# Top-k token selection rewritten: logits by token from the search's tile, a shorter step chain, gates between the lists, lists of two experts in column tiles

**Trace summary.** The page is one execution under the profiler, slowest core; times in us unless marked ns, Lnnn a source line. Parts: engine busy times, 40 slices in busy tenths (PEclk is TensorE's granted clock), DMA queues, the critical chain, the costliest instruction groups (busy, mean ns, idle before and its releaser), DMA issues. The chain is left out here.

```text
span 4004.8 us, 56465 instructions
## 1 busy us (share of the span) xinstructions
PE 3661.8 (91%) x20457; PEld 2508.7 (63%) x20457; DVE 2291.9 (57%) x5022; ACT 1476.8 (37%) x2763; POOL 658.8 (16%) x852
## 2 busy tenths in 40 slices
PE   4899999999999999999999716799999999999995
PEld 3555555555555555555555306688888888888884
DVE  2576665765665666656657376344544444445456
ACT  1243443443444434434434302333333333333335
POOL 2022121121121221211211200011111111111113
PEclk7999999999999999999999855899999999999997
DMA  5134233233433351433233200433444333334458
GB/s 164 43 106 133 60 96 117 50 105 101 107 81 88 88 143 49 107 106 74 82 101 75 75 0 6 145 117 121 124 128 123 119 117 116 121 117 128 123 167 307
DMA packets 188919, 423.54 MB, mean 106 GB/s; under 512 B 39840, under 2 KB 42912, under 8 KB 180512
## 3 DMA queue, kind: packets, MB, share of 16 engines
q1 hardware_dynamic: 162032, 367.97, 29.9%
q0 software_dynamic: 14400, 35.14, 4.4%
q10 hardware_dynamic: 12288, 17.83, 1.5%
HBM read 246.75 MB, written 72.38 MB: 80 GB/s over the span
## 5 line engine op out<-in xcount | busy, mean ns | idle before, releaser
L795 ACT ACTIVATE probs<-scores_t 128x512 f32<-128x512 f32 (+3 forms) x1536 | 662.3, 497 | 618.3 <-PE scores_t L665 564.9
L1717 PE MATMUL m_ps_h<-m_tokens_t,m_w_parts 128*128 128x512 f32 x3072 | 740.6, 391 | 1.6 <-DVE m_tokens_t L1599 1.6
L1717 PE MATMUL m_ps_y<-m_w_parts,m_hidden_parts 128*128 128x512 f32 x3072 | 737.4, 390 | 0.6
L1717 PEld LDWEIGHTS m_ps_y<-m_w_parts,m_hidden_parts 128*128 128x128 f32 x3072 | 575.4, 188 | 125.8 <-issue 6.2
L1717 PEld LDWEIGHTS m_ps_h<-m_tokens_t,m_w_parts 128*128 128x128 f32 x3072 | 576.1, 188 | 120.3 <-issue 2.0
L851 DVE CUSTOM_DVE_ANT_0 shared_banks<-shared_banks,mask_q_rows 128x128 f32<-128x128 f32 (+3 forms) x1024 | 478.9, 514 | 252.5 <-PE shared_banks L622 247.3
L622 PE MATMUL shared_banks<-k_operands,q_operands 96*128 96x512 f32 (+3 forms) x1536 | 501.9, 385 | 42.5 <-DVE max_slots L851 17.9
L665 PE MATMUL scores_t<-q_operands,k_operands 128*128 128x512 f32 (+3 forms) x1536 | 489.2, 376 | 35.1 <-ACT probs L795 27.0
L622 PEld LDWEIGHTS shared_banks<-k_operands,q_operands 96*128 96x128 f32 x1536 | 280.0, 191 | 302.1 <-issue 115.3
L1535 ACT ACTIVATE m_hidden<-m_ps_h,m_b 128x512 f32<-128x512 f32 x256 | 176.6, 690 | 792.1 <-PE m_ps_h L1717 779.0
L528 POOL TENSOR_SCALAR_AFFINE_SELECT probs<-probs 128x256 f32<-128x256 f32 x512 | 219.9, 432 | 1374.7 <-ACT probs L795 1373.9
(11 more groups left out here) (218 smaller groups left out, 3211.9 us busy)
## 6 DMA issues: line engine op xcount, KB each, us to landing
m_w_raw<-in_w1T SPq DMA_DIRECT2D x64, 1024.0 KB, 5.2
m_w_raw<-in_w2T SPq DMA_DIRECT2D x64, 1024.0 KB, 7.5
q_operands<-natural SPq DMA_DIRECT2D x384, 128.0 KB, 2.5
k_operands<-natural SPq DMA_DIRECT2D x384, 128.0 KB, 2.5
wqk_group<-scratch_wqk SPq DMA_DIRECT2D x32, 1024.0 KB, 6.0
natural<-in_xT SPq DMA_DIRECT2D x8, 2048.0 KB, 9.5
x_residual<-in_x ACTq DMA_DIRECT2D x64, 256.0 KB, 2.9
scratch_x<-probs SPq DMA_DIRECT2D x64, 256.0 KB, 2.2
```

Source lines behind the costliest of these rows:

```text
L795: act.activation(probs[:, slot_of(k, h // 2), h % 2, c0:HALF], st[:, (HG * k + h) % SCORE_BANKS, c0:HALF], ACT.Exp, scale=SCALE).then_inc( ...
L1717: mm = pe.matmul(bank, a, b, start=(first and n == 0), stop=(final and n == len(pairs) - 1))
```

**Timings so far.**

| what | us |
|---|---|
| kernel, median of three | 4001.27 |
| profiled execution: its time, and the span in the trace | 4006.51, 4004.8 |
| last attention work on VectorE ends | 2279.2 |
| selection's first transfer is issued | 2286.94 |
| transfer of `s_x` (512 KB), issue to landing | 5.7 |
| transfer of `s_logits` (512 KB), issue to landing | 9.7 |
| first count of the search starts | 2311.92 |
| end of the search's last step | 2412.4 |
| gates on VectorE, start and end | 2432.88, 2438.1 |
| transfer of the gates to the table, issue to landing | 8.6 |
| first and last matmul of the lists | 2440.6, 2503.7 |
| experts' first transfer is issued | 2506.58 |

**Task.**

```python
x = layernorm(x + attention(x))
xf = x.reshape(8192, 512)
xn = xf / sqrt(mean(xf * xf) + 1e-5) * norm_weight
logits = xn @ router_weight.T + router_bias        # 8192 x 16
probs = softmax(logits)
_, idx = top_k(logits.T, 512)                      # per expert, over tokens
xe = xn[idx]
y = gelu(xe @ fc1.T + b1) @ fc2.T + b2             # per expert
gates = take_along_axis(probs.T, idx, axis=1)
out = scatter_add(y * gates) / scatter_add(gates)  # where a token was taken
x = layernorm(x + out)
```

**Modification.**

- The token-major logits are turned from the tile that the search uses (`s_x`, eight transposes of 128 x 128), not from a second load (64 transposes of 16 x 128). The reduction and the subtraction on them move behind the search, ScalarE's exponential with them.
- A step of the search builds its candidates in two operations from the number of candidates kept, where it had a comparison, three predicated copies and an OR. The first step counts one candidate and not three. The loops are unrolled, also those of the lists.
- Constants are made in another order, some on GpSimd or between the search's steps.
- The gates are computed in four pieces between the lists, and stored after the sixth of eight pairs.
- Lists are made for two experts at a time: their matmuls alternate between two column tiles of TensorE's array, in the same bank. One of the two products with the chunk number moves from VectorE to GpSimd. Joins, copies and stores are one per pair.

```diff
+            for it in range(PAIRS):
+                sp.wait_ge(list_ready, it + 1)
+                sp.dma_start(list_dram[2 * it:2 * it + 2, :].rearrange("a (h l) -> (a h) l", l=LO_N), lists[:, it % 2, :]
+                             ).then_inc(list_out[it % 2], 16)
+                if it == GATES_AT:
+                    sp.wait_ge(gates_ready, 1)
+                    sp.dma_start(table.rearrange("(c p) k -> p c k", p=P)[:, :, D:TABLE], gated[:]).then_inc(probs_out, 16)
...
+            for it in range(PAIRS):
+                b = it % 2
+                pool.wait_ge(rows_ready, 2 * it + 1)
+                if it >= 2:
+                    pool.wait_ge(list_mm, it - 1)
+                pool.tensor_tensor(oh_tok[:, b, 1, 1], oh_row[:, b, 1], cid[:].unsqueeze(1).to_broadcast([P, HI_N, NCH]),
+                                   ALU.mult).then_inc(row_chunks, 1)
...
-            for c in range(NCH):
-                mm = pe.transpose(ps_lg[:, c, :], logits[:, c * P:(c + 1) * P], ident[0:E_N, 0:E_N])
-            mm.then_inc(lg_full, 1)
...
+            for b in range(TT):
+                mm = pe.transpose(ps_lg[:, b, :], x[:, b * P:(b + 1) * P], ident[0:ROWS, 0:ROWS])
+            mm.then_inc(lg_full, 1)
...
+            for it in range(PAIRS):
...
+                for n in range(NCH):
+                    for r in range(2):
+                        mm = pe.matmul(ps_list[r * PAIR:(r + 1) * PAIR, b, 0:LO_N],
+                                       oh_tok[:, b, r, :, :, n].rearrange("p a h -> p (a h)"), oh_col[:, b, r, :, n],
+                                       start=(n == 0), stop=(n == NCH - 1), tile_position=(0, r * PAIR))
+                mm.then_inc(list_mm, 1)
...
-                dve.tensor_tensor(keep[:], ps_cnt[:, 5:8], small[:, 3:4].to_broadcast([ROWS, 3]), ALU.is_ge
-                                  ).then_inc(d, 1)
-                for j in range(3):
-                    plain(dve, d, done + 3 + j, passed)
-                    dve.copy_predicated(thr[:], keep[:, j:j + 1].bitcast(U32), cand[:, j:j + 1]).then_inc(d, 1)
-                dve.wait_ge(d, done + 6)
...
+            for i in range(SEARCHES):
+                now, then_at = cand[:, i % 2], cand[:, (i + 1) % 2]
+                for j in range(1 if i == 0 else 3):
+                    ins = dve.tensor_scalar(junk[:, j], xs[:], now[:, j + 1:j + 2].bitcast(F32), None, ALU.is_ge, ALU.add,
                                             accum_out=counts[:, j:j + 1])
                 ins.then_inc(counted, 1)
...
+                    dve.scalar_tensor_tensor(out=next_i[:], in0=steps_i[:], scalar=shift_of(i + 1),
+                                             in1=now[:, 0:1].to_broadcast([ROWS, 4]), op0=ALU.logical_shift_left,
+                                             op1=ALU.bitwise_or).then_inc(d, 1)
...
                 dve.wait_ge(grouped, i + 2)
...
+                    then(dve.tensor_scalar(keep[:], ps_cnt[:, 5:8], small[:, 3:4], None, ALU.is_ge, ALU.add,
+                                           accum_out=kept[:]))
+                    then(dve.tensor_copy(kept_i[:], kept[:]))
+                then(dve.scalar_tensor_tensor(out=then_at, in0=kept_i[:].to_broadcast([ROWS, 4]), scalar=shift_of(i),
+                                              in1=next_i[:], op0=ALU.logical_shift_left, op1=ALU.bitwise_or))
...
+            for it in range(PAIRS):
+                b = it % 2
+                if it >= 2:
+                    dve.wait_ge(list_mm, it - 1)
+                for r in (1, 0):
+                    e = 2 * it + r
+                    dve.tensor_tensor(oh_row[:, b, r], row[:, e:e + 1, :].to_broadcast([P, HI_N, NCH]),
+                                      iota[:, 0:HI_N, :], ALU.is_equal).then_inc(rows_ready, 1)
                 for r in range(2):
                     e = 2 * it + r
...
+                    dve.tensor_tensor(oh_col[:, b, r], col[:, e:e + 1, :].to_broadcast([P, LO_N, NCH]),
                                       iota[:], ALU.is_equal)
...
+                dve.tensor_tensor(oh_tok[:, b, 0, 1], oh_row[:, b, 0], cid[:].unsqueeze(1).to_broadcast([P, HI_N, NCH]),
+                                  ALU.mult).then_inc(onehots, 1)
+                if 1 <= it <= 4:
+                    dve.wait_ge(d, step[0])
+                    gate(it - 1)
+                if it > 0:
+                    write_list(it - 1)
+            write_list(PAIRS - 1)
```

More of the change, by code:

```diff
@@ L936, in build_selection @@
     HI_N = max(CAP // LO_N, 1)
+    PAIR = 2 * HI_N
     with ExitStack() as ctx:
@@ L940, in build_selection @@
         sem = lambda name: ctx.enter_context(nc.semaphore(name))
-        logits = sb("s_logits", [E_N, N])
         ident = sb("s_ident", [P, P])
@@ L948, in build_selection @@
         xs = sb("s_x_signed", [ROWS, T])
-        junk = sb("s_junk", [ROWS, T])
+        junk = sb("s_junk", [ROWS, 3, T])
         gt = sb("s_above", [ROWS, T])
@@ L956, in build_selection @@
         small = sb("s_small", [ROWS, 16])
-        bits = sb("s_bits", [ROWS, 3], I32)
+        steps_i = sb("s_steps", [ROWS, 4], I32)
+        next_i = sb("s_next", [ROWS, 4], I32)
         counts = sb("s_counts", [ROWS, 3])
-        thr = sb("s_threshold", [ROWS, 1], I32)
-        cand = sb("s_candidates", [ROWS, 3], I32)
+        cand = sb("s_candidates", [ROWS, 2, 4], I32)
         keep = sb("s_keep", [ROWS, 3])
+        kept = sb("s_kept", [ROWS, 1])
+        kept_i = sb("s_kept_i", [ROWS, 1], I32)
         place = sb("s_place_tokens", [P, E_N, NB, TT], I32)
@@ L974, in build_selection @@
         gsum = sb("s_gate_sums", [P, 3, NCH])
[L975 to L981, removed]
+        oh_row = sb("s_row_onehot", [P, 2, 2, HI_N, NCH], BF16)
@@ L982, in build_selection @@
+        oh_tok = sb("s_row_tokens", [P, 2, 2, 2, HI_N, NCH], BF16)
+        oh_col = sb("s_col_onehot", [P, 2, 2, LO_N, NCH], BF16)
+        join = sb("s_join", [2 * PAIR, PAIR])
+        parts = sb("s_list_parts", [2 * PAIR, 2, LO_N])
+        lists = sb("s_list", [PAIR, 2, LO_N], U32)
+        ps_lg = ps("s_ps_lg", [P, TT, ROWS])
         ps_pos = ps("s_ps_pos", [P, TT, ROWS])
         ps_cnt = ps("s_ps_cnt", [ROWS, 16])
-        ps_join = ps("s_ps_join", [HI_N, HALF])
-        ps_list = ps("s_ps_list", [2 * HI_N, 2, HALF])
+        ps_join = ps("s_ps_join", [PAIR, HALF])
@@ L986, in build_selection @@
+        ps_list = ps("s_ps_list", [2 * PAIR, 2, HALF])
         consts, made, x_in, lg_full = sem("s_consts"), sem("s_made"), sem("s_x_in"), sem("s_lg_full")
-        logits_in = sem("s_logits_in")
         d = sem("s_dve_step")
         shifted, exped, gates_ready, probs_out = sem("s_shifted"), sem("s_exped"), sem("s_gates_ready"), sem("s_probs_out")
-        passed = sem("s_passed")
         counted, grouped = sem("s_counted"), sem("s_grouped")
         tallied, offset = sem("s_tallied"), sem("s_offset")
-        pos_ready, pos_turned, rows_ready, row_pids, onehots, list_mm, list_ready, list_copied, joined = (
-            sem("s_pos_ready"), sem("s_pos_turned"), sem("s_rows_ready"), sem("s_row_pids"), sem("s_onehots"),
-            sem("s_list_mm"), sem("s_list_ready"), sem("s_list_copied"), sem("s_joined"))
@@ L996, in build_selection @@
-        join_zero, pid_ready, pe_passed = sem("s_join_zero"), sem("s_pid_ready"), sem("s_pe_passed")
+        pos_ready, pos_turned, rows_ready, row_pids, row_chunks, onehots, list_mm, list_ready, list_copied, joined = (
+            sem("s_pos_ready"), sem("s_pos_turned"), sem("s_rows_ready"), sem("s_row_pids"), sem("s_row_chunks"),
+            sem("s_onehots"), sem("s_list_mm"), sem("s_list_ready"), sem("s_list_copied"), sem("s_joined"))
+        join_zero, pid_ready = sem("s_join_zero"), sem("s_pid_ready")
@@ L997, in build_selection @@
         list_out = [sem(f"s_list_out{r}") for r in range(2)]
         block = ctx.enter_context(nc.Block())
[L1000 to L1012, removed]
@@ L1015, in build_selection, with shift_of @@
-        join_bank = (ps_pos[0:HI_N, 0, 0:LO_N], ps_join[:, 0:LO_N])
+        PAIRS = E_N // 2
         BITS = 31
         SEARCHES = 1 + (BITS - 1) // 2
+        GATES_AT = 5
+        join_bank = (ps_pos[0:PAIR, 0, 0:LO_N], ps_join[:, 0:LO_N])
+        def shift_of(i):
+            return BITS - 1 - 2 * i
         @block.sync
@@ L1023, in _ @@
             sp.dma_start(x[:], logits_dram.rearrange("e (s t) -> (e s) t", t=T)).then_inc(x_in, 16)
[L1024 to L1032, removed]
+            for it in range(PAIRS):
[5 more added lines that the diff above has]
+                    sp.dma_start(table.rearrange("(c p) k -> p c k", p=P)[:, :, D:TABLE], gated[:]).then_inc(probs_out, 16)
             sp.wait_ge(probs_out, 16)
             for r in range(2):
-                sp.wait_ge(list_out[r], 16 * E_N // 2)
+                sp.wait_ge(list_out[r], 16 * PAIRS // 2)
         @block.gpsimd
@@ L1040, in _ @@
             pool.memset(same[:], 1.0).then_inc(made, 1)
```

(203 more changed lines are left out.)

8 lines of the change are left out of this document (removed).

**Estimate beforehand.** Selection, between attention and the experts with nothing overlapping it, was taken to pass all its savings to the end: 16 + 17 + 4 + 4 + 15 = 56 us less, giving 3945 us, between 3935 and 3963.

**Outcome.** The edit hardly moved the run time (-0.47%).

The changed kernel takes 3980.02 us (median of five, 3978.84 to 3986.1); the kernel before took 3999.98 us beside it (median of five). The ratio is 0.9953, with a 95% interval of 0.9939 to 0.9966: 20 us faster, where 56 were forecast, and outside the forecast range.

What follows compares the result with a forecast made beforehand.

Steps and rivals of the forecast that it cites:

- the 15 us forecast for the lists: Token lists: 15 us less taken, gates partly counted apart; 21 less with overlap, otherwise only the gates, less 1.5 us.
- Start of the search: Selection before the first count: the search needs only its own tile and starts near 2296 us, 16 us less.
- Steps of the search: Search loop: four small operations and a predicate chain become three, 1.15 us less in each of 15 steps, 17 us.
- a first step with one count: First step of the search: it counts once and not three times, 4 us less.
- Gates: Head of the token lists: the gates' 5.2 us move between the lists, partly hidden; 4 us in the sum.
- Matmuls in neighbouring column tiles overlap: Token lists on TensorE: neighbouring matmuls in different column tiles overlap, lists about 45 us for 66; two chances in three.
- With overlap a pair falls to VectorE's 4.3 us: Token lists: if column tiles overlap, a pair falls from 7.9 us to VectorE's 4.3, plus the gates.
- GpSimd's product may hold a pair up: Token lists: the product newly on GpSimd may delay a pair; no size given.
- The forecast's case for a slower kernel: List matmuls: alternating column tiles expose every weight load at 109 ns, 50 us more, kernel about 4011 us; chance 0.01.

**Why the prediction was wrong.**

It forecast 56 us faster; the kernel became 20 us faster (3999.98 to 3980.02 us). Nearly the whole miss lies in one stretch, the making of the token lists.

**The main cause.** The new list loop, which handles two experts (a pair) at a time, makes VectorE and TensorE take turns. VectorE makes the one-hot matrices of a pair, TensorE multiplies them, and a small last matmul, the join, puts a list together. VectorE waits for the join of the previous pair before it starts the next pair's one-hots, and TensorE issues that join behind the matmuls of the pair just made. A pair costs 12.3 us where two experts cost 7.9 before, and the lists take 94.0 us and not 66.4. With nothing altered but the write of each list moved one pair later, the lists took 60.2 us and the kernel 3950.6 us, 29 us less than the changed kernel. The change had also moved one product per pair, that of a one-hot matrix with the chunk numbers, from VectorE to GpSimd; with it back on VectorE in either kernel, the later write took the lists from 82.0 to 52.2 us and the kernel from 3972.2 to 3941.5. The order of the writes and this move together account for the miss: with both undone the kernel took 3941.5 us, inside the forecast range of 3935 to 3963. That it landed there is partly luck: the 15 us forecast for the lists weighed 21 with overlap against next to nothing without, and the 14 us then measured come from a pair limited by TensorE at 5.8 us, not by VectorE at the forecast 4.3.

Step by step:

- *Start of the search, 16 us forecast, 18.3 measured: right.* The search no longer waits for a second load of the logits and its 64 transposes. The transfer of its own tile, now alone, landed in 3.3 us and not in the 5.7 that it took beside the other.
- *Steps of the search, 17 us forecast for shorter steps and 4 us for a first step with one count, 18.5 and 4.0 measured: right.* From TensorE's answer to the next count it is 0.65 us, estimated as 0.7, and 1.85 before. (Five operations stood there, a comparison, three predicated copies and an OR; the forecast spoke of four and a chain.)
- *Gates, 4 us forecast: right that they would leave the head of the lists.* The stretch from the search's end to the first one-hot fell by 5.7 us, and most pieces ran while VectorE would have waited for TensorE. One did not stay hidden: in the pair with the last piece, a product of 1.21 us, GpSimd's product took 6.5 us and not 5.4, and the pair 13.5 us and not 12.3.
- *Matmuls in neighbouring column tiles overlap, two chances in three: right in kind, smaller in size.* A matmul costs 43 ns and not 60; with the tiles not alternating, 56 ns, and the kernel took 3994.3 us. The forecast pair of 4.3 us, VectorE's work, left TensorE less than that; its 128 matmuls take 5.5 us. The Trainium skill, "TensorE: Matmul & The Clock Gate", section "Measured speedup vs the span model", has 2.38 times for three column tiles at 512 columns; here two tiles at 32 columns give 1.3 (7.23 by 5.51 us), in a stretch granted half the clock, 1.2 GHz. No run here compares tiled with untiled matmuls at 512 columns alone.
- *With overlap a pair falls to VectorE's 4.3 us: this is the step that failed.* The forecast took a pair's time to be that of its busiest engine. A pair took 12.3 us, since the engines wait for each other in turn. The forecast didn't ask which pair's join VectorE waits for, nor where that join stands in TensorE's order. The forecast gain of 15 us became a loss of 27.6, 43 us in all. That is more than the whole miss of 36, because the stretches ahead of the lists gave 46.5 us where 41 were forecast.
- *GpSimd's product may hold a pair up: named, but not priced.* In the last six pairs TensorE waited for it every time, 40.4 us in all. With the product put back on VectorE, and nothing else altered, the kernel took 3972.2 us, about 8 us less, and the lists 82.0 us, 12 less.

The forecast's case for a slower kernel, weight loads that show in full at 109 ns when column tiles alternate, did not come about: a matmul with its weight load took 43 ns there. The 109 ns were the time of a whole transpose of another shape.

**What to carry to other kernels.**

For a loop shared by several engines, write down for each wait which iteration's result it wants and what stands ahead of that result in the producer's order; a wait for the iteration just before, whose producer sits behind the current one's work, turns the maximum over the engines into their sum. Look at it again when the unit of the loop gets wider: here VectorE waited for the expert two back before and after, but with pairs that is one iteration back and not two, and one iteration more was worth 29 us. Before a VectorE operation goes to GpSimd, look at what VectorE does meanwhile: the product of 0.67 us took 5.4 there, and a pair 12.3 us and not 10.9.

**What the runs showed of the hardware that was not expected.**

GpSimd's product of 128x1024 bf16 comes in three durations, about 2.5, 5.4 and 6.5 us. The timeline of the changed kernel, the first pair and a later one:

```profile
2383.93 2.40 POOL L1060 TENSOR_TENSOR s_row_tokens<-s_row_onehot,s_chunk 128x1024 bf16<-128x1024 bf16 x1 [98.41 <-DVE s_row_onehot L1259]
2384.27 4.27 DVE L1263 TENSOR_TENSOR s_col_onehot<-s_list_col,s_iota 128x2048 bf16<-128x2048 bf16 x2
...
2426.94 6.51 POOL L1060 TENSOR_TENSOR s_row_tokens<-s_row_onehot,s_chunk 128x1024 bf16<-128x1024 bf16 x1 [6.96 <-DVE s_row_onehot L1259]
2427.39 2.34 DVE L1263 TENSOR_TENSOR s_col_onehot<-s_list_col,s_iota 128x2048 bf16<-128x2048 bf16 x2
...
2430.26 1.21 DVE L1242 TENSOR_TENSOR s_gated<-s_gated,s_gate_sums 128x1024 f32<-128x1024 f32 x1
```

Either GpSimd takes 2.4 us and VectorE's two operations beside it 4.27 us and not 2.34, or VectorE keeps its pace and GpSimd ends about 2 us behind the last of VectorE's products: 5.4 us as a rule, 6.5 where the gates' product stands next in VectorE's queue. By these times one engine waits while the other works. By the Trainium skill, "SBUF — State Buffer", section "Who interferes with whom", a VectorE instruction with two inputs in SBUF contends with a GpSimd instruction that reads SBUF. The traces agree: the products above read two tiles in SBUF each, and the pair in which VectorE's next gate operation is a reduction with one input shows 5.38 us again (at 2402.13 us), not 6.5. Which of the two goes first varied between pairs of the same loop (2.56 and 5.39 us in the kernel that writes its lists one pair later), and what decides it stays open.

With the same code for attention in all six traces, the first transfer behind it was issued anywhere from 2278.5 to 2288.2 us. A difference of a few us between single profiles of this kernel has to be placed in a stretch before it is given to an edit.
